# Four-layer conditioned transformer, 48 items in slots: placing of the products with the values, of the turns back and of the MLP parts changed

### What is the reference?

```python
def _attn(q, k, v):                       # every layer, 16 heads
    scores = jnp.einsum('bhnd,bhmd->bhnm', q, k) * HD ** (-0.5)
    p = jax.nn.softmax(scores, axis=-1)
    o = jnp.einsum('bhnm,bhmd->bhnd', p, v)
    return o.transpose(0, 2, 1, 3).reshape(o.shape[0], o.shape[2], -1)
...
h = _ln(x, ln1_w, ln1_b) * (1 + sc1[:, None, :]) + sh1[:, None, :]
q, k, v = jnp.split(h @ Wqkv + bqkv, 3, axis=-1)
x = x + _attn(q, k, v) @ Wos + bos
h = _ln(x, ln2_w, ln2_b) * (1 + sc2[:, None, :]) + sh2[:, None, :]
x = x + _attn(h @ Wq + bq, context @ Wk + bk, context @ Wv + bv) @ Woc + boc
h = _ln(x, ln3_w, ln3_b) * (1 + sc3[:, None, :]) + sh3[:, None, :]
x = x + jax.nn.gelu(h @ W1 + b1) @ W2 + b2
```

### What does the change do?

In wide slots the products of the probabilities of quad n-2 with the values go behind the scores of quad n and the turns of quad n-1; VectorE divides behind its maxima and differences. The turn back of a wide quad moves from two slots behind the quad to three, right behind the scores, and for rope quads too it is made in halves of 64 rows into two banks, as it was for plain quads. The output of a wide item is one slot later. MLP items that lie among narrow slots have their up part one slot later and ahead of the narrow q and k projections, behind the down part of the one before; `shared` (slots in which ScalarE takes a quarter of the differences) has a new condition. In non-wide slots the rope multiplications go last on VectorE and GpSimd. At the end of the kernel the third MLP item from the end has its norm, up (in two parts), gelu and down earlier, and the last item's normalization is finished by VectorE. Before the first items, idle matmuls are 1 + 2 instead of 5.

```diff
 def attention_out_slot(i):
-    return FIRST[i] + (QUADS + 1 if is_wide(i) else QUADS + 3)
+    return FIRST[i] + (QUADS + 3 if is_narrow(i) else QUADS + 2)
-TAIL_NORM = {ITEMS - 3: SLOTS + 1, ITEMS - 2: SLOTS + 2, ITEMS - 1: SLOTS + 5}
-TAIL_UP = {ITEMS - 3: SLOTS + 3, ITEMS - 2: SLOTS + 4, ITEMS - 1: SLOTS + 5}
-TAIL_GELU = {ITEMS - 3: SLOTS + 3, ITEMS - 2: SLOTS + 5, ITEMS - 1: SLOTS + 5}
-TAIL_DOWN = {ITEMS - 3: SLOTS + 5, ITEMS - 2: SLOTS + 6, ITEMS - 1: SLOTS + 6}
+TAIL_NORM = {ITEMS - 3: SLOTS - 2, ITEMS - 2: SLOTS + 2, ITEMS - 1: SLOTS + 5}
+TAIL_UP = {ITEMS - 3: SLOTS, ITEMS - 2: SLOTS + 4, ITEMS - 1: SLOTS + 5}
+TAIL_GELU = {ITEMS - 3: SLOTS + 2, ITEMS - 2: SLOTS + 4, ITEMS - 1: SLOTS + 5}
+TAIL_DOWN = {ITEMS - 3: SLOTS + 4, ITEMS - 2: SLOTS + 6, ITEMS - 1: SLOTS + 6}
+SPLIT = ITEMS - 3
+def mlp_slot(i):
+    return attention_out_slot(i - PAIRS) + (3 if GLU[layer_of(i)] else 2)
+def among_narrow(i):
+    return is_mlp(i) and i not in TAIL_UP and {mlp_slot(i) - 1, mlp_slot(i) + 1} <= set(NARROW_NO)
 def up_slot(i):
-    return TAIL_UP.get(i, attention_out_slot(i - PAIRS) + (3 if GLU[layer_of(i)] else 2))
+    return TAIL_UP.get(i, mlp_slot(i) + among_narrow(i))
...
 def shared(n):
-    return n in NARROW_NO and not ups_at(n - 1)
+    return n in NARROW_NO and not gelus_at(n - 1) and n - 2 not in WIDE_NO
...
+def heads_first(n):
+    return n >= SLOTS or any(among_narrow(i) for i in ups_at(n))
+def results_at(n):
+    early = [i for i in downs_at(n) if among_narrow(i)]
+    late = [i for i in downs_at(n) if i not in early]
+    return early + (late + outs_at(n) if n in NARROW_NO else outs_at(n) + late)
...
@@ gpsimd, normalize(i)
+                if i == ITEMS - 1:
+                    return
                 pool.wait_ge(rstd_ready, k + 1)
...
@@ scalar, take_back(n)
-                if n in PLAIN_NO:
-                    for half in range(2):
-                        dst = oT[e % 2][:, 2 * q:2 * q + 2, :].rearrange("p g (b h n) -> p h (g b) n", b=NB, n=HALF)[:, half]
-                        nc.scalar.copy(dst, ring(("back", n, half))[:, 0:W].rearrange("p (j n) -> p j n", n=HALF)
-                                       ).then_inc(oT_ready, 1)
-                else:
-                    nc.scalar.copy(oT[e % 2][:, 2 * q:2 * q + 2, :], ring(("back", n, 0)).rearrange("p (g c) -> p g c", g=2)
+                for half in range(2):
+                    dst = oT[e % 2][:, 2 * q:2 * q + 2, :].rearrange("p g (b h n) -> p h (g b) n", b=NB, n=HALF)[:, half]
+                    nc.scalar.copy(dst, ring(("back", n, half))[:, 0:W].rearrange("p (j n) -> p j n", n=HALF)
                                    ).then_inc(oT_ready, 1)
...
@@ vector, slots
-                if n - 2 in WIDE_NO:
-                    divide(n - 2)
                 if n in QUAD:
                     take_top(n)
                     shift(n)
+                if n - 2 in WIDE_NO:
+                    divide(n - 2)
...
+                        if i + PAIRS == ITEMS - 1:
+                            finish_normalize(ITEMS - 1)
...
@@ tensor, turn_back(n)
-                halves = 2 if n in PLAIN_NO else 1
-                dst = [await_place(("back", n, half)) for half in range(halves)]
+                dst = [await_place(("back", n, half)) for half in range(2)]
...
-                        for half in range(halves):
-                            rows = slice(N * half, N * half + N)
-                            last = nc.tensor.transpose(dst[half][:, (NB * g + b) * N:(NB * g + b + 1) * N],
+                        for half in range(2):
+                            rows = slice(HALF * half, HALF * half + HALF)
+                            last = nc.tensor.transpose(dst[half][:, (NB * g + b) * HALF:(NB * g + b + 1) * HALF],
                                                        o64[k % 2][rows, b, g * P:(g + 1) * P], ident[rows, rows])
...
@@ tensor, slots
+            run_idle(1)
             pe.wait_ge(consts_ready, 14)
             for n in range(START, END):
+                if n in QUAD:
+                    scores(n)
+                if n - 3 in WIDE_NO:
+                    turn_back(n - 3)
+                if n - 1 in QUAD:
+                    turn(n - 1)
                 if n - 2 in WIDE_NO:
                     apply_probs(n - 2)
-                if n in QUAD:
-                    scores(n)
-                if n - 1 in QUAD:
-                    turn(n - 1)
...
-                if back_early(n - 2):
-                    turn_back(n - 2)
...
+                if heads_first(n) and pair_end(n - 3):
+                    turn_heads8(n - 3)
                 for i in norms_at(n):
                     turn_norm(i)
                     if i == 0:
-                        run_idle(5)
+                        run_idle(2)
                 for m in wide_qk_at(n):
                     project_qk(m)
+                for i in results_at(n):
+                    if among_narrow(i):
+                        mlp_down(i)
+                for i in ups_at(n):
+                    if among_narrow(i):
+                        mlp_up(i)
                 for i in narrow_qk_at(n):
                     project_qk8(i)
...
-                if n - 2 in WIDE_NO and not back_early(n - 2):
-                    turn_back(n - 2)
-                if pair_end(n - 3):
+                if not heads_first(n) and pair_end(n - 3):
                     turn_heads8(n - 3)
...
+                if up_slot(SPLIT) + 2 == n:
+                    mlp_up(SPLIT, range(F // 2, F))
                 for i in ups_at(n):
-                    mlp_up(i)
+                    if not among_narrow(i):
+                        mlp_up(i, range(F // 2 if i == SPLIT else F))
```

More of the change, by code:

```diff
@@ L205 @@
 LAST, LAST_ITEM = max(QUAD), max(NARROW_ITEMS)
-OUT_ORDER = [i for n in range(START, END) for i in outs_at(n) + downs_at(n)]
+OUT_ORDER = [i for n in range(START, END) for i in results_at(n)]
 OUT_NO = numbered(OUT_ORDER)
 NORM_NO = numbered(list(range(PAIRS)) + [i + PAIRS for n in range(START, END) for i in late_stats_at(n) + [
-    j for j in outs_at(n) + downs_at(n) if stats_slot(j) == n] if i + PAIRS < ITEMS])
+    j for j in results_at(n) if stats_slot(j) == n] if i + PAIRS < ITEMS])
 NORMT_NO = numbered(i for n in range(START, END) for i in early_norms_at(n) + norms_at(n))
@@ L227 @@
 LENT, LENT_AT, BACK_AT = (2, 3), PLAIN_SLOTS[0], PLAIN_SLOTS[-1]
-BACK_NO = numbered((n, half) for n in WIDE_SLOTS for half in range(2 if n in PLAIN_NO else 1))
+BACK_NO = numbered((n, half) for n in WIDE_SLOTS for half in range(2))
 LENGTH = {"mod": 1.2, "heads": 1.0, "heads8": 0.95, "turned": 0.3, "back8": 0.25, "ctx": 0.3, "ctx_norm": 0.3, "ctx_proj": 0.45,
@@ L247, in ring_places, with place @@
     pe, act, dve, probs = 0.0, 0.0, 0.0, {}
-    def place(key, banks=1):
+    def place(key, banks=1, among=range(BANKS)):
         nonlocal pe, act, dve
-        at = min((range(r, r + banks) for r in range(BANKS + 1 - banks)), key=lambda some: max(free[r] for r in some))
+        at = min((range(r, r + banks) for r in among if r + banks <= BANKS), key=lambda some: max(free[r] for r in some))
         places[key] = (at, [there[r] for r in at])
@@ L260, in place, with place_up @@
             there[r], free[r] = key, done
+    def place_up(n, i):
+        nonlocal act
+        if n in QUAD:
+            act += TABLES
+        if n in WIDE_NO and i not in GLU_MLP:
+            at = min((range(r, r + 2) for r in range(RING_AT, BANKS, 2)), key=lambda some: max(free[r] for r in some))
+            for u in range(2):
+                place(("up", i, u), among=(at[u],))
+        else:
+            for u in range(F if i in GLU_MLP else 1 if i == SPLIT else 2):
+                place(("up", i, u))
+        if n in QUAD:
+            act += TABLES
     place(("mod", 0))
     for n in range(START, END):
-        if n - 2 in WIDE_NO:
-            pe = max(pe, probs[n - 2])
-            place(("heads", n - 2), 2)
         if n == BACK_AT + 1:
@@ L278, in ring_places @@
                 free[r] = never
+        if n - 3 in WIDE_NO:
+            for half in range(2):
+                place(("back", n - 3, half))
         if n - 1 in QUAD:
@@ L285, in ring_places @@
             probs[n - 1] = act
+        if n - 2 in WIDE_NO:
+            pe = max(pe, probs[n - 2])
+            place(("heads", n - 2), 2)
         for i in back8_at(n):
             place(("back8", i))
-        if back_early(n - 2):
-            for half in range(2):
-                place(("back", n - 2, half))
         for i in early_norms_at(n):
@@ L310, in ring_places @@
                 dve += 1.4
+        for i in results_at(n):
+            if among_narrow(i):
+                place(("out", i))
+        for i in ups_at(n):
+            if among_narrow(i):
+                place_up(n, i)
         for i in narrow_qk_at(n):
             place(("qk8", i))
-        if n - 2 in WIDE_NO and not back_early(n - 2):
-            for half in range(2 if n - 2 in PLAIN_NO else 1):
```

(89 more changed lines are left out.)

22 lines of the change are left out of this document (10 added, 12 removed).

### What did one profiled run look like?

How to read it: one execution, slowest core, us unless ns; L and a number is a source line. 1 busy time by engine, 2 the same in 40 slices (tenths; PEclk the granted TensorE clock), 3 DMA queues, 4 the chain that set the end, 5 groups by cost and what they waited for, 6 DMA issues and landing times.

```text
span 749.4 us, 24360 instructions
## 1 busy us (share of the span) xinstructions
PE 705.2 (94%) x10134; PEld 582.7 (78%) x10134; DVE 508.0 (68%) x817; ACT 436.1 (58%) x942; POOL 374.1 (50%) x590
## 2 busy tenths in 40 slices
PE   8899989899999999999999999999999978999877
PEld 7777767688788788787888888887888866777666
DVE  4899967587887977777454546455545556889682
ACT  3767676656535535636547455546456456677754
POOL 5467548999999999798111301110111304343322
PEclk9999999999999999999999999999999999999999
DMA  8400300000000030000002000000000000000000
GB/s 316 188 3 3 115 2 1 2 2 2 2 2 2 2 115 2 2 2 2 2 14 102 2 2 2 2 2 2 2 2 2 3 1 2 3 2 3 2 9 22
DMA packets 5676, 17.73 MB, mean 24 GB/s; under 512 B 1473, under 2 KB 3777, under 8 KB 4801
## 3 DMA queue, kind: packets, MB, share of 16 engines
q1 hardware_dynamic: 5568, 16.18, 5.8%
HBM read 15.65 MB, written 0.52 MB: 22 GB/s over the span
## 4 chain that ended last, share of the span: by engine, by line
PE 78%; DVE 13%; POOL 4%; issue 3%; ACT 2%; DMA 0%; POOLq 0%; ACTq 0%; DVEq 0%
PE ps L1229 9%; PE ps L1415 9%; PE ps L1347 8%; PE ps L1348 7%; PE ps L1391 7%; PE ps L1258 7%; DVE top L1022 6%; PE ps L1214 5%; PE ps L1195 5%; PE ps L1204 4%; DVE shifted L1035 4%; PE ps L1281 4%; PE ps L1294 3%; PE ps L1244 3%; PE ps L1372 3%
## 5 line engine op out<-in xcount | busy, mean ns | idle before, releaser
L806 ACT ACTIVATE probsT<-ps 128x512 f32<-128x512 f32 x216 | 121.8, 597 | 238.9 <-PE ps L1258 235.3
L1022 DVE TENSOR_REDUCE top<-ps 128x8 f32<-128x1024 f32 x128 | 156.4, 1222 | 36.5 <-PE ps L1195 26.1
L648 POOL TENSOR_TENSOR var_eps<-mean_var,epsilon 128x2 f32<-128x2 f32 x47 | 9.6, 204 | 280.3 <-DVE mean_var L967 280.3
L1035 DVE TENSOR_TENSOR shifted<-ps,top 128x1024 f32<-128x1024 f32 (+1 forms) x128 | 141.0, 1101 | 4.4
L723 POOL TENSOR_TENSOR qk<-unrotated,small_sb 128x512 f32<-128x512 f32 x64 | 103.3, 1633 | 14.5 <-ACT unrotated L887 14.1
L1229 PEld LDWEIGHTS ps<-v,probsT 128*64 128x64 f32 x2048 | 65.2, 137 | 35.8 <-issue 19.1
L1258 PE MATMUL ps<-small_sb,shifted 64*128 64x64 f32 x2048 | 89.7, 227 | 2.5 <-DVE mod_sum L994 1.4
L1258 PEld LDWEIGHTS ps<-small_sb,shifted 64*128 64x128 f32 x2048 | 75.8, 139 | 14.6 <-issue 4.0
L1114 DVE TENSOR_TENSOR xs<-ps,xs 128x256 f32<-128x256 f32 x48 | 20.2, 421 | 93.3 <-PE ps L1415 67.7
L1347 PE MATMUL ps<-hT,wide_w 128*128 128x256 f32 x256 | 81.6, 400 | 0.2 <-ACT probsT L806 0.2
L729 POOL TENSOR_TENSOR qk<-by_cos,qk 128x512 f32<-128x512 f32 x64 | 81.7, 1297 | 0.0
(11 more groups left out here) (132 smaller groups left out, 1320.1 us busy)
## 6 DMA issues: line engine op xcount, KB each, us to landing
wide_w<-weights_dram SPq DMA_DIRECT2D x4, 2048.0 KB, 9.0
w_sb<-weights_dram SPq DMA_DIRECT2D x3, 512.0 KB, 13.0
wide_w<-mod_w_dram SPq DMA_DIRECT2D x1, 1408.0 KB, 10.0
small_sb<-small_dram SPq DMA_DIRECT2D x1, 1233.5 KB, 7.0
w_sb<-weights_dram SPq DMA_DIRECT2D x4, 256.0 KB, 11.7
w_sb<-weights_dram SPq DMA_DIRECT2D x1, 768.0 KB, 14.4
xs<-x_dram SPq DMA_DIRECT2D x4, 128.0 KB, 3.3
out_dram<-xs SPq DMA_DIRECT2D x4, 128.0 KB, 1.8
```

The lines of the kernel that those rows point to most:

```text
L806: nc.scalar.activation(probsT[PROBS_AT[n]][:, :, HALF * half:HALF * half + HALF], ring(("turned", n, half)).rearrange("p (j n) -> p j n", ...
L1022: nc.vector.tensor_reduce(top[k % 2][:].rearrange("p (h b) -> p h b", h=banks), score_blocks(n), AX.X, ALU.max, negate=True).then_inc(top_ ...
L1035: nc.vector.tensor_tensor(shifted[k % 2][:, 0:some * each, :].rearrange("p (h b) m -> p h b m", b=each), score_blocks(n)[:, 0:some], top[k ...
```

### How long did it take before?

| | before |
|---|---|
| time, median of 3 runs | 751.44 us (749.73 to 758.28) |
| profiled execution, its own time | 751.4 us |
| span of its trace | 749.4 us |
| TensorE matmuls busy | 705.2 us, 94% of the span |
| VectorE busy | 508.0 us, 68% |
| ScalarE busy | 436.1 us, 58% |
| GpSimd busy | 374.1 us, 50% |
| mean granted TensorE clock | 0.998 |

### Faster or slower?

The kernel now needs 3.1% more time.

| | before | after |
|---|---|---|
| median time, 4 runs each | 751.17 us (749.73 to 758.28) | 775.63 us (774.04 to 776.20) |
| ratio, 95% interval | | 1.031 (1.0282 to 1.0338) |
| span of the profiled execution | 749.4 us | 774.4 us |
| TensorE busy | 705.2 us, 94% | 707.7 us, 91% |
| granted TensorE clock, mean | 0.998 | 0.989 |

What follows compares the result with a forecast made beforehand. The prediction took TensorE to bound the wide layers. It summed 5.7 us from the rope turn back, 2.5 at the end and 2 for borders, narrow MLP parts and start to about 10 us, giving 741.3 us, range 736 to 748.

Steps and rivals of the forecast that it cites:

- TensorE bounds the kernel in the wide layers: Rope stretch from 200 to 380 us: TensorE busy 177.05 of 180 us, so a microsecond taken from it should come off the time.
- Putting the products behind the transposes: Wide slots: the products' later place neither adds nor removes work and TensorE hardly waits there, so it was given nothing.
- the way to end slower: Wide slots: bank waits of about 0.3 us in each of 64, 19 us, about 760 us; slower by over 1%: chance 0.06.
- The firm part: Turn back of 32 rope quads: halves instead of whole blocks cut TensorE from 19.2 to 13.5 us, so 5.7 us go.
- The second bank of the turn back: Rope quads: the turn back's extra bank may, with heads' banks held longer, bring new waits that eat part of the gain.
- 2.5 us at the end: Kernel end: 1.79 us of a down projection leave the chain, and the last normalization, finished on VectorE, saves about 0.7 us.
- 2 us for borders, MLP places and start: Borders, narrow MLP parts and fewer idle matmuls at the start: 2 us, guessed from TensorE's idle 11 and 14 us.

### Why was the prediction wrong?

The change makes the kernel 3.1% slower (751.17 to 775.63 us) where 1.3% faster was forecast. The main cause is the new order in wide slots. A rope slot has four banks of PSUM outside the scores. Behind the scores TensorE now turns back a quad (two banks), turns the differences (two banks), and then wants two adjacent banks for the products with the values; it must wait until ScalarE has read what was just written, 0.79 us in a typical slot and 19.3 us over 29 slots. With only the order put back, products ahead of the scores and everything else of the change kept, the kernel took 752.59 us, 23.0 less and the same as before (ratio 1.0003). In that kernel the other parts of the change about cancel: against the kernel before, the rope layer takes 4.8 us less and the tail 5.1 us more.

Point by point:

- **"TensorE bounds the kernel in the wide layers."** Right for the kernel before, 177.05 of 180 us busy. But the prediction treated this as a property of the stage. It holds only as long as the order leaves each result a bank that was read long ago: after the change the same stretch of 180 us has TensorE busy for 162.37 us.
- **"Putting the products behind the transposes neither adds nor removes work, and TensorE hardly waits there, so I give it nothing."** This step failed. It named the bank waits as the way to end slower (about 0.3 us in each of 64 wide slots, 760 us) and then left them out of the sum. Counting the banks would have settled it: four in the ring, two for the turn back, two for the turns, none left, in nearly every rope slot. The waits were 0.67 us on average (19.3 over 29), about twice the guess, and 25 of the 29 were in rope slots, since plain slots lend two more banks; that the total comes near the 19 us of the warning is chance. Of the warning's two reasons, the second bank of the turn back took part, but no wait of the steady rope slots came from the products' own banks, held longer. There the products themselves waited, for the bank of the turns: after the change they waited 0.79 us (once 0.74) for each of the 21 rope quads whose two banks included the first half of the turns, and 0.29 us or less for all others. That the lack of a free bank is the mechanism, and not the later place itself, was shown by keeping the products late but moving the rope turn back behind the projections and giving both their own banks: the wait on turned blocks fell from 19.3 to 2.2 us, all of it in plain slots, and the products took 1.08 us from start to next start in both orders. The kernel still took 769.51 us, as the turn back costs more in that place (next point). In the plain stage the order costs another 4.3 us (232.50 against 228.23). There the longer hold of the products' banks did cost time: 3.0 us of it lie in four slots in which a projection waits for a bank until VectorE's later division has read it, and 1.1 in three in which the products wait.
- **"The firm part is the turn back of rope quads", 5.7 us.** Its reading was wrong, though a similar amount was there. The 19.2 and 13.5 us are busy time, and busy spans of pipelined matmuls overlap their neighbours: the four whole blocks of a quad are busy for 0.60 us, but the next matmul starts 0.44 us behind their start. What counts is the step, the distance from the start of the turn back to the next start. In the kernel before with the halves alone (rope quads turned back in two parts of 64 rows, each into its own bank), busy time fell, yet the kernel took 755.88 us against 750.16 (ratio 1.005). Its trace shows 2.2 us of the difference in 30 rope slots, and the rest is open. There, between projections that use 96 and 128 rows, the halves step in 0.39 us instead of 0.44, and the steps beside them grow by 0.09 and 0.10. Between scores and turns, themselves in tiles of 32 and 64 rows, the halves step in 0.30 us. With the order put back and the halves in that place, eight steady rope slots take 55.48 us instead of 56.45, 0.12 us a slot, by estimate 3.9 us in 32. The gain belonged to halves and place together.
- **The second bank of the turn back, which was to eat part of the gain.** It takes part in the waits but is worth its price: with whole blocks in one bank and the new order kept, the products of rope quads waited 11.9 us instead of 17.9, but the whole blocks stepped in 0.59 us between scores and turns, and the kernel took 782.18 us, 6.6 us more.
- **2.5 us at the end.** Missed, and it turned into a loss of 5.9 us (24.08 to 29.95). The second part of the up projection was given the bank of the first, whose gelu runs two slots later behind a table load of 1.28 us. TensorE waited 3.1 us, to 754.65 us. In the stretch of this wait, 751 to 755 us, the granted clock fell to a mean of 0.73, and from 755 to 760 us it was 0.50 (1.2 GHz instead of 2.4); 16 matmuls of the down projection took 3.41 us on the chain where 1.79 were forecast to leave it. With another bank for that part the clock stayed at 1.00, the tail took 24.70 us and the kernel 770.62. Even then it gains nothing: the last item's normalization moved to VectorE is done 0.7 us sooner, as estimated, but its turn stands in TensorE's order behind the down and up projections of other items. From the last statistics to the last up projection 5.7 us pass instead of 4.9.
- **2 us for borders, MLP places and start.** Not there. MLP items put back to their old places left the time as it was (775.45 us): about 2 us lost before the rope layer, 2.9 us won in layer 3. The guess named TensorE's idle times in the first and the last narrow layer, 11 and 14 us; in the trace of the kernel before they are 11.0 us of 118.4 and 18.1 us of 122.4, and no part of them was won.

The Trainium skill, "TensorEngine Tiling (Array Packing)", section "Gotcha 1: PSUM Pressure", says that row tiling raises the need for PSUM banks, as different row tiles write to different ones. The trace agrees: the halves take two banks of the four, the turns the other two, and the products waited 17.9 us for them in the rope quads. The Trainium skill, "TensorE: Matmul & The Clock Gate", section "The mechanism", says that a weight load overlaps running matmuls only where their row groups differ. The steps here (0.30 us beside other row tiles, 0.39 to 0.40 beside full rows) agree with it, and so do 0.59 us for whole blocks beside row tiles against 0.44 beside full rows, though no run here isolates the weight loads.

### What carries over to other kernels?

Before reordering work on a bound engine, count the buffers: for each result list the banks it can take and what wrote them last; a slot that fills all of them ahead of a result puts another engine's read on the path. The bank written last counts most: here products beside the bank of the turns waited 0.79 us, beside those of the turn back 0.29 or less. Price a step of TensorE by the distance from its start to the next start, with its neighbours as they will be, not by busy time of a group somewhere else. Where buffers are given out by a model of time, look at what it believes about frees that come later by program order: here one such belief cost 5.0 us of 775.

### What did the runs show of the hardware?

- The same eight 64-row transposes cost a step of 0.30 us between matmuls of 32 and 64 rows and 0.39 to 0.40 us between matmuls of 96 and 128 rows, and in the second place they also lengthened the steps on both sides by about 0.1 us each. Four 128-row transposes there stepped in 0.44 us, so halving them made the slot longer, 6.21 us instead of 6.06. It is the other way round between matmuls of 32 and 64 rows: there the four 128-row transposes stepped in 0.59 us, twice the 0.30 of the halves.
- With one wait of TensorE of 3.1 us in the tail, ended at 754.65 us, the granted clock was 0.73 on average from 751 to 755 us and 0.50 from 755 to 760 us; without that wait the same work ran at 1.00 throughout, though TensorE was busy only 17.60 of 24.70 us.
